# Split weights of experts 3 to 7 made by casting and accumulating DMAs, with the down products of experts 3 to 6 split too

## The chip, the cores and the metric

One Trainium2 chip, 8 cores, each with its own slice of the tokens and a full copy of the weights; the cores don't talk to each other. The metric is the device time of the slowest core in microseconds (us). TensorE is PE, VectorE DVE, ScalarE ACT, GpSimd POOL and SyncE SP.

## The reference

```python
mod = (silu(c) @ wmod).reshape(2, 6, 1, -1); sa, ca, ga, sb, cb, gb = ...   # ga, gb pushed away from 0
h = layernorm(x) * (1 + ca) + sa
x = x + ga * attention(h)            # segments of 4 tokens, 8 heads, D = 128
h = layernorm(x) * (1 + cb) + sb
# FFN: E = 8 experts, H = 128, F = 512
g = einsum('bsh,ehf->ebsf', h, w_gate); u = einsum('bsh,ehf->ebsf', h, w_up)
expert_out = einsum('ebsf,efh->ebsh', silu(g) * u, w_down)
cw = softmax(h @ w_router) * softmax(h @ w_gating / 0.1);  cw = cw / (sum(cw) + 1e-9)
x = x + gb * einsum('ebsh,bse->bsh', expert_out, cw)
```

x is (2, 1024, 128) in float32, so each core has 256 tokens (N = 256). All weights of the experts together are 6.3 MB in float32, 786 KB an expert.

## The kernel before

The first third (to 21 us of the span) is the modulation, the layer norm, the attention, the second layer norm and h2, its modulated output. The rest is the expert stage. It runs over 16 pairs p; a pair is two of the four 128-wide chunks of one expert's hidden layer, so expert e = p // 2. For each pair PE computes g (two chunks of 256 columns) and u, ACT takes silu of g, DVE multiplies it by u into `act_f` (`times`, L690), and PE multiplies that by the down weights into `e_ps`, LAG = 3 pairs later: in round p it does g and u of pair p and then the down product of pair p - 3. When an expert is whole, DVE weighs it by its gate (`take`, L697) and adds it (`add`, L705). Expert 7's weight is put into h2 beforehand (h2w), and its down product (L416, `down_last`) goes straight to the output layout. In rounds 5 to 8 PE also spreads the gate weights over the partitions (cwB, L584), which ACT copies out (L388).

There are two ways to multiply. Exact (`exact`, L423): float32, and every matmul stands in the trace as two instructions. Split (`three`, L428 to L430): with weights and input each as a rounded part (hi) and a rest (lo) in fp32r, three fp32r matmuls (w_lo by hi, w_hi by hi, w_hi by lo). Experts 0 to 2 are exact throughout; from expert 3 (FIRST_SPLIT, pair 6) on g and u are split; all down products are exact.

The split weights are made on the core: `split_to` on ACT rounds one 128x512 part w_raw into w_hi (L332), according to HI_AT, which says how many parts are done by the end of round p; each pass stands behind the silu (and the cwB copy) of that round. POOL then subtracts (`split_low`, L247). PE waits in `up_split` at the first pair of each expert for the part it needs.

Order of the queues: each engine works through its own list in program order and waits at the head of it. SP loads x, the attention's weights, and then all eight experts (L260), each with its semaphore. POOL's list is: masks and gate GA, ga_diag, the second rstd (which the second layer norm waits for), cb_one, gate GB, then the ten subtractions.

Of the kernel before, what the change touches and what calls it, by code (L numbers as in the profile page):

```python
# [23 lines left out]
F32 = mybir.dt.float32  # L24
# [29 lines left out]

LAG = 3
RING = 4
SPREAD = 10

FIRST_SPLIT = 3
HI_AT = {0: 1, 1: 2, 2: 3, 3: 4, 4: 5, 5: 6, 6: 7, 7: 8, 8: 9, 9: 10}  # L60

# [9 lines left out]
def adaln_block(nc, xs, mod_a, attn_qk, attn_v, late, experts, out_t):  # L71
# [13 lines left out]
    TH = TILES * HEADS  # L85
    GROUPS = 2 * TILES
    assert D == P and N == TILES * P

    with ExitStack() as ctx:
        def sb(name, shape, dt=F32):  # L90
            return ctx.enter_context(nc.sbuf_tensor(name, shape, dt))
# [4 lines left out]
        def sem(name):  # L96
            return ctx.enter_context(nc.semaphore(name))


        w_raw = sb("w_raw", [P, E, 3, F])  # L100
        w_hi = sb("w_hi", [P, E - FIRST_SPLIT, 2, F], F32R)
        w_lo = sb("w_lo", [P, E - FIRST_SPLIT, 2, F], F32R)
        x = sb("x", [P, N + N_COLS])
# [84 lines left out]
        x_in, mod_a_in, attn_qk_in, attn_v_in, late_in = sem("x_in"), sem("mod_a_in"), sem("attn_qk_in"), sem("attn_v_in"), sem("late_in")  # L188
        w_in = [sem(f"w_in{e}") for e in range(E)]
        stored = sem("stored")  # L190
# [21 lines left out]
        h2w_ready, h2w_hi_ready, h2w_lo_ready = sem("h2w_ready"), sem("h2w_hi_ready"), sem("h2w_lo_ready")  # L212
        h2_hi_ready, h2_lo_ready, w_hi_done, w_lo_done = sem("h2_hi_ready"), sem("h2_lo_ready"), sem("w_hi_done"), sem("w_lo_done")
        g_up, u_up, silu_done, act_done, down_up, last_up = (
            sem("g_up"), sem("u_up"), sem("silu_done"), sem("act_done"), sem("down_up"), sem("last_up"))
        part_done, acc_done, out_done = sem("part_done"), sem("acc_done"), sem("out_done")

# [24 lines left out]

        def split_low(eng, i):

            e, m = divmod(i, 2)
            eng.wait_ge(w_hi_done, i + 1)
            eng.tensor_tensor(w_lo[:, e, m, :], w_raw[:, e + FIRST_SPLIT, m, :], w_hi[:, e, m, :].bitcast(F32), ALU.subtract).then_inc(w_lo_done, 1)  # L247

        block = ctx.enter_context(nc.Block())

        @block.sync
        def _(sp):
            sp.dma_start(x[:, :], xs).then_inc(x_in, 16)
            sp.dma_start(attn_qk_sb[:, :], attn_qk).then_inc(attn_qk_in, 16)
            sp.dma_start(mod_a_sb[:, :], mod_a).then_inc(mod_a_in, 16)
            sp.wait_ge(attn_qk_in, 16)
            sp.dma_start(attn_v_sb[:, :], attn_v).then_inc(attn_v_in, 16)
            sp.dma_start(late_sb[:, :], late).then_inc(late_in, 16)
            for e in range(E):
                sp.dma_start(w_raw[:, e, :, :].rearrange("p m f -> p (m f)"), experts[e]).then_inc(w_in[e], 16)  # L260
            sp.wait_ge(out_done, 1)
            sp.dma_start(out_t[:, tile(0)], acc[:, tile(0)]).then_inc(stored, 16)
            sp.wait_ge(stored, 32)

        @block.gpsimd
        def _(pool):
# [13 lines left out]
            def gate(i):  # L280
# [42 lines left out]
        @block.scalar
        def _(act):
            parts = [0]

            def split_to(end):

                for i in range(parts[0], end):
                    e, m = divmod(i, 2)  # L330
                    act.wait_ge(w_in[e + FIRST_SPLIT], 16)
                    act.activation(w_hi[:, e, m, :], w_raw[:, e + FIRST_SPLIT, m, :], ACT.Copy).then_inc(w_hi_done, 1)  # L332
                parts[0] = max(parts[0], end)

            def silu(p):
# [42 lines left out]
            act.activation(h2[:, tile(1)], x2T_ps[1][:, 0:P], ACT.Identity, scale=cb_one[:, :], bias=raw_mods[:, SB:SB + 1]).then_inc(h2_by_act, 1)  # L378
            for p in range(PAIRS):
                if p == PE_AT["cwT"]:  # L380

                    act.wait_ge(cwT_up, 1)
                    act.activation(cwT[:, :], m_ps[0][0:2 * E, 0:N], ACT.Copy).then_inc(cwT_ready, 1)
                silu(p)
                i = p - PE_AT["cwB"]
                if 0 <= i < E // 2:
                    act.wait_ge(cwB_up, i + 1)
                    act.activation(cwB[:, 2 * i:2 * i + 2, :], m_ps[(i + 1) % 2][:, :].rearrange("p (e n) -> p e n", e=2),  # L388
                                   ACT.Copy).then_inc(cwB_ready, 1)
                split_to(HI_AT.get(p, 0))  # L390
# [12 lines left out]
        def _(pe):  # L403
# [20 lines left out]

            def three(out, e, m, chunk, moving):

                hi, lo = moving
                pe.matmul(out, w_lo[:, e - FIRST_SPLIT, m, tile(chunk)], hi[:, :], start=True, stop=False)  # L428
                pe.matmul(out, w_hi[:, e - FIRST_SPLIT, m, tile(chunk)], hi[:, :], start=False, stop=False)  # L429
                return pe.matmul(out, w_hi[:, e - FIRST_SPLIT, m, tile(chunk)], lo[:, :], start=False, stop=True)  # L430

            def up_split(p):
# [15 lines left out]
                pe.wait_ge(act_done, p - 1)
# [23 lines left out]
            def down(p):  # L472
# [98 lines left out]
            for p in range(PAIRS + LAG):  # L571
# [5 lines left out]
                if 0 <= i < E // 2:  # L577
# [19 lines left out]
        def _(dve):  # L597
# [87 lines left out]
            def times(p):  # L685
# [164 lines left out]
```

## Time and profile before

| | us |
|---|---|
| median of 3 runs (67.12 to 67.57) | 67.44 |
| the profiled execution | 67.41 |
| its span on core 7, the slowest | 65.3 |
| spans of the eight cores | 62.7 to 65.3 |
| PE busy / DVE / ACT / POOL | 59.8 / 31.7 / 25.1 / 21.9 |

Between the span (first to last instruction) and the execution's time lie 2.1 us. "Busy" counts instructions under way; those of PE overlap, so starts are the better measure of its rate. Rows of a timeline give start and length in us, engine, line, operation, output and inputs with their shapes, how many instructions were merged (x4), and in brackets the idle time before and who ended it.

### The profile page before, as it was taken

What the parts mean: (1) busy time and instruction counts of PE and PEld (TensorE: products, weight loads), DVE (VectorE), ACT (ScalarE), POOL (GpSimd) and SP (SyncE); (2) the same over time, 40 slices, a digit from 0 to 9 for tenths busy, and PEclk for the clock granted to TensorE, in tenths of its full rate; (3) what the DMA queues carried; (4) which work ended last, traced back from release to release, by engine and by line L of the source; (5) the groups of instructions that cost most, each with busy time, mean ns of one, the idle gap of its engine ahead of it and who ended that gap; (6) DMA issues with size and microseconds to landing.
All of it is one profiled execution on the core that took longest, in us unless ns stands there. A gap on an engine that the chain in (4) does not pass through costs nothing.

```text
span 65.3 us, 1054 instructions; the slowest of 8 cores (62.7 to 65.3 us)
## 1 busy us (share of the span) xinstructions
PE 59.8 (92%) x364; PEld 53.9 (83%) x364; DVE 31.7 (49%) x95; ACT 25.1 (38%) x50; POOL 21.9 (34%) x40
## 2 busy tenths in 40 slices
PE   3992999998998999999999999999999999999950
PEld 3982989997795888888878898989999999999940
DVE  1053052757364185987046523540890953648540
ACT  5300042346244248660098364666463123303000
POOL 4945800550037100005999926436720000000000
DMA  0718969999999999710000000000000000000002
GB/s 0 205 49 278 113 214 260 301 316 297 297 346 365 315 354 365 293 69 0 0 0 0 0 0 0 10 0 5 0 0 0 0 0 0 0 0 10 0 0 80
DMA packets 2165, 7.42 MB, mean 114 GB/s; under 512 B 240, under 2 KB 1008, under 8 KB 2160
## 3 DMA queue, kind: packets, MB, share of 16 engines
q1 hardware_dynamic: 2016, 7.29, 36.8%
q10 hardware_dynamic: 144, 0.07, 0.3%
q8 instruction: 3, 0.05, 0.3%
q14 instruction: 2, 0.02, 0.1%
HBM read 7.22 MB, written 0.13 MB: 113 GB/s over the span
## 4 chain that ended last, share of the span: by engine, by line
PE 79%; DMA 7%; DVE 5%; issue 2%; SPq 1%; POOL 1%; ACT 1%; DVEq 0%; ACTq 0%
PE e L423 20%; PE g L423 8%; PE u L423 8%; DMA mod_a_sb<-mod_a 7%; PE g L429 4%; PE g L428 4%; PE u L429 4%; PE u L430 4%; PE u L428 4%; PE g L430 4%; PE m L416 3%; PE m L584 3%; PE g L546 2%; PE m L525 2%; PE g L490 2%
## 5 line engine op out<-in xcount | busy, mean ns | idle before, releaser
L690 DVE TENSOR_TENSOR act_f<-silu_g,u 128x512 f32<-128x512 f32 x16 | 11.0, 685 | 14.2 <-PE u L430 10.2
L247 POOL TENSOR_TENSOR w_lo<-w_raw,w_hi 128x512 fp32r<-128x512 f32 x10 | 12.8, 1302 | 13.6 <-DVE h_lo L796 8.7
L339 ACT ACTIVATE silu_g<-g 128x512 f32<-128x512 f32 x16 | 9.5, 595 | 14.5 <-PE g L430 11.3
L423 PE MATMUL e<-act_f,w_raw 128*128 128x256 f32 x56 | 14.6, 386 | 0.0
L423 PEld LDWEIGHTS e<-act_f,w_raw 128*128 128x128 f32 x56 | 9.8, 189 | 1.4
L428 PE MATMUL g<-h_hi,w_lo 128*128 128x256 f32 x20 | 7.5, 373 | 0.0
L406 PE MATMUL m<-idle 128*128 128x128 f32 x28 | 6.0, 374 | 1.1 <-DVE idle L715 1.1
L423 PE MATMUL g<-h,w_raw 128*128 128x256 f32 x24 | 6.3, 383 | 0.2 <-ACT h L378 0.2
L406 PEld LDWEIGHTS m<-idle 128*128 128x128 f32 x28 | 5.4, 281 | 1.1 <-DVE idle L715 1.1
L423 PE MATMUL u<-h,w_raw 128*128 128x256 f32 x24 | 6.2, 382 | 0.0
L332 ACT ACTIVATE w_hi<-w_raw 128x512 fp32r<-128x512 f32 x10 | 6.2, 621 | 0.0
L429 PE MATMUL g<-h_hi,w_hi 128*128 128x256 f32 x20 | 5.6, 279 | 0.0
L430 PE MATMUL g<-h_lo,w_hi 128*128 128x256 f32 x20 | 5.6, 278 | 0.0
L423 PEld LDWEIGHTS g<-h,w_raw 128*128 128x128 f32 x24 | 4.4, 190 | 0.9 <-ACT h L378 0.4
L423 PEld LDWEIGHTS u<-h,w_raw 128*128 128x128 f32 x24 | 4.5, 190 | 0.6
L697 DVE SCALAR_TENSOR_TENSOR part<-e,gates,cwB 128x256 f32<-128x256 f32 x7 | 3.4, 480 | 2.5 <-PE e L423 2.2
L429 PE MATMUL u<-h_hi,w_hi 128*128 128x256 f32 x16 | 4.5, 279 | 0.0
L428 PE MATMUL u<-h_hi,w_lo 128*128 128x256 f32 x16 | 4.5, 278 | 0.0
L430 PE MATMUL u<-h_lo,w_hi 128*128 128x256 f32 x16 | 4.5, 278 | 0.0
L428 PEld LDWEIGHTS g<-h_hi,w_lo 128*128 128x128 f32 x20 | 3.8, 189 | 0.3
L429 PEld LDWEIGHTS g<-h_hi,w_hi 128*128 128x128 f32 x20 | 3.8, 189 | 0.3
L430 PEld LDWEIGHTS g<-h_lo,w_hi 128*128 128x128 f32 x20 | 3.8, 188 | 0.0
(154 smaller groups left out, 92.1 us busy)
## 6 DMA issues: line engine op xcount, KB each, us to landing
w_raw<-experts SPq DMA_DIRECT2D x8, 768.0 KB, 15.2
late_sb<-late SPq DMA_DIRECT2D x1, 264.0 KB, 3.3
attn_qk_sb<-attn_qk SPq DMA_DIRECT2D x1, 192.0 KB, 2.6
attn_v_sb<-attn_v SPq DMA_DIRECT2D x1, 192.0 KB, 2.9
x<-xs SPq DMA_DIRECT2D x1, 132.0 KB, 2.4
mod_a_sb<-mod_a SPq DMA_DIRECT2D x1, 128.0 KB, 4.3
out_t<-acc SPq DMA_DIRECT2D x1, 64.0 KB, 1.6
out_t<-acc ACTq DMA_DIRECT2D x1, 64.0 KB, 1.6
```

The source lines that it names most:

```text
L247: eng.tensor_tensor(w_lo[:, e, m, :], w_raw[:, e + FIRST_SPLIT, m, :], w_hi[:, e, m, :].bitcast(F32), ALU.subtract).then_inc(w_lo_done, 1)
L332: act.activation(w_hi[:, e, m, :], w_raw[:, e + FIRST_SPLIT, m, :], ACT.Copy).then_inc(w_hi_done, 1)
L339: act.activation(silu_g[:, p % 2, :], g_ps[p % 2][:, :], ACT.Silu).then_inc(silu_done, 1)
L406: pe.matmul(bank[:, 0:P], idle[:, :], idle[:, :], start=True, stop=True)
L416: last = pe.matmul(last_ps[t], w_raw[:, E - 1, 2, tile(first + c)], act_f[:, p % RING, c * N + t * P:c * N + (t + 1) * P], start=p == IN_P ...
L423: return pe.matmul(out, w_raw[:, e, m, tile(chunk)], moving, start=first, stop=end)
L428: pe.matmul(out, w_lo[:, e - FIRST_SPLIT, m, tile(chunk)], hi[:, :], start=True, stop=False)
L429: pe.matmul(out, w_hi[:, e - FIRST_SPLIT, m, tile(chunk)], hi[:, :], start=False, stop=False)
L430: return pe.matmul(out, w_hi[:, e - FIRST_SPLIT, m, tile(chunk)], lo[:, :], start=False, stop=True)
L584: last = pe.matmul(m_ps[(i + 1) % 2][:, c * N:(c + 1) * N], pick_r[:, 2 * i + c, :], cwT[:, :], start=True, stop=True)
L690: dve.tensor_tensor(act_f[:, p % RING, :], silu_g[:, p % 2, :], u_ps[p % 2][:, :], ALU.mult).then_inc(act_done, 1)
L697: dve.scalar_tensor_tensor(out=part[:, e % 2, :], in0=e_ps[e % 2][:, 0:N], scalar=gates[:, GB:GB + 1], in1=cwB[:, e, :], op0=ALU.mult, op1 ...
```

## The change

For experts 3 to 7 the raw weights are no longer loaded. POOL issues a DMA for each expert that casts float32 to fp32r on the way from HBM into w_hi, two of them after ga_diag and three after gate GB. ACT writes w_lo = -w_hi, part by part. When all parts of an expert are negated, POOL issues a DMA that adds the float32 weights from HBM to w_lo in place, which leaves the rest. PE waits for that DMA at the first pair of the expert. SP loads experts 0 to 2 and the down weights of expert 7 (w_last), which stay exact. The down products of experts 3 to 6 (pairs 6 to 13) are split as well: their weights are the third part of the same tiles, and their input is rounded by ACT (`high`, one pair late, ahead of the silu) and its rest is made by DVE (`low`, behind `times`). HI_AT now counts negated parts, 14 in all: three for each of experts 3 to 6, two for expert 7.

```diff
+EARLY_CASTS = 2
-HI_AT = {0: 1, 1: 2, 2: 3, 3: 4, 4: 5, 5: 6, 6: 7, 7: 8, 8: 9, 9: 10}
+HI_AT = {0: 1, 1: 2, 2: 3, 3: 5, 4: 6, 5: 7, 6: 8, 7: 9, 8: 10, 9: 11, 10: 13, 11: 14}
...
+    SPLITS = [(e, m) for e in range(FIRST_SPLIT, E) for m in range(3 if e < E - 1 else 2)]
+    SPLIT_PAIR = FIRST_SPLIT * PAIRS_E
...
-        w_raw = sb("w_raw", [P, E, 3, F])
-        w_hi = sb("w_hi", [P, E - FIRST_SPLIT, 2, F], F32R)
-        w_lo = sb("w_lo", [P, E - FIRST_SPLIT, 2, F], F32R)
+        w_raw = sb("w_raw", [P, FIRST_SPLIT, 3, F])
+        w_last = sb("w_last", [P, F])
+        w_hi = sb("w_hi", [P, E - FIRST_SPLIT, 3, F], F32R)
+        w_lo = sb("w_lo", [P, E - FIRST_SPLIT, 3, F], F32R)
...
@@ sync @@
-            for e in range(E):
+            for e in range(FIRST_SPLIT):
                 sp.dma_start(w_raw[:, e, :, :].rearrange("p m f -> p (m f)"), experts[e]).then_inc(w_in[e], 16)
+            sp.dma_start(w_last[:, :], experts[E - 1][:, 2 * F:3 * F]).then_inc(w_last_in, 16)
@@ gpsimd @@
+            def cast(e):
+                pool.dma_start(split_parts(w_hi, e), experts[e][:, 0:parts_of(e) * F]).then_inc(w_hi_in[e], 16)
...
             pool.tensor_tensor(ga_diag[:, :], ident[:, :], gates[:, 0:1].to_broadcast([P, D]), ALU.mult).then_inc(gate_ready, 1)
+            for e in range(FIRST_SPLIT, FIRST_SPLIT + EARLY_CASTS):
+                cast(e)
             rstd_of(1)
...
             gate(GB).then_inc(gb_ready, 1)
-            pool.wait_ge(cw_ready, 1)
-            pool.wait_ge(h2_lo_ready, 1)
-            for i in range(2 * (E - FIRST_SPLIT)):
-                split_low(pool, i)
+            for e in range(FIRST_SPLIT + EARLY_CASTS, E):
+                cast(e)
+            for e in range(FIRST_SPLIT, E):
+                pool.wait_ge(w_neg_done, min(len(SPLITS), 3 * (e - FIRST_SPLIT + 1)))
+                pool.dma_start(split_parts(w_lo, e), experts[e][:, 0:parts_of(e) * F], accum_op=ALU.add).then_inc(w_lo_in[e], 16)
@@ scalar @@
-            def split_to(end):
+            def negate_to(end):
                 for i in range(parts[0], end):
-                    e, m = divmod(i, 2)
-                    act.wait_ge(w_in[e + FIRST_SPLIT], 16)
-                    act.activation(w_hi[:, e, m, :], w_raw[:, e + FIRST_SPLIT, m, :], ACT.Copy).then_inc(w_hi_done, 1)
+                    e, m = SPLITS[i]
+                    act.wait_ge(w_hi_in[e], 16)
+                    act.activation(w_lo[:, e - FIRST_SPLIT, m, :], w_hi[:, e - FIRST_SPLIT, m, :].bitcast(F32), ACT.Copy, scale=-1.0).then_inc(w_neg_done, 1)
...
+            def high(p):
+                act.wait_ge(act_done, p + 1)
+                if p >= RING:
+                    act.wait_ge(down_up, p + 1 - RING)
+                act.activation(act_hi[:, p % RING, :], act_f[:, p % RING, :], ACT.Copy).then_inc(hi_done, 1)
...
             for p in range(PAIRS):
+                if SPLIT_PAIR < p <= IN_PARTS:
+                    high(p - 1)
...
@@ tensor, up_split @@
                 if p % PAIRS_E == 0:
-                    pe.wait_ge(w_lo_done, 2 * (e - FIRST_SPLIT) + 1)
+                    pe.wait_ge(w_lo_in[e], 16)
...
+            def down_split(p):
+                e, first = p // PAIRS_E, 2 * (p % PAIRS_E)
+                if p % PAIRS_E == 0:
+                    pe.wait_ge(part_done, e - 1)
+                pe.wait_ge(lo_done, p + 1 - SPLIT_PAIR)
+                for c in range(2):
+                    n = slice(c * N, (c + 1) * N)
+                    last = three(e_ps[e % 2][:, 0:N], e, 2, first + c, (act_hi[:, p % RING, n], act_lo[:, p % RING, n]),
+                                 p % PAIRS_E == 0 and c == 0, p % PAIRS_E == PAIRS_E - 1 and c == 1)
+                last.then_inc(down_up, 1)
...
-                if 0 <= p - LAG < IN_PARTS:
+                if 0 <= p - LAG < SPLIT_PAIR:
                     down(p - LAG)
+                elif SPLIT_PAIR <= p - LAG < IN_PARTS:
+                    down_split(p - LAG)
@@ vector @@
+            def low(p):
+                dve.wait_ge(hi_done, p + 1 - SPLIT_PAIR)
+                dve.tensor_tensor(act_lo[:, p % RING, :], act_f[:, p % RING, :], act_hi[:, p % RING, :].bitcast(F32), ALU.subtract).then_inc(lo_done, 1)
...
                 times(p)
+                if SPLIT_PAIR < p <= IN_PARTS:
+                    low(p - 1)
```

## Rows read from the trace of the kernel before

**Rows 1.** Page, part 4, the chain that ended last: shares of the span by engine

```profile
PE 79%; DMA 7%; DVE 5%; issue 2%; SPq 1%; POOL 1%; ACT 1%; DVEq 0%; ACTq 0%
```

**Rows 2.** Stretches of core 7; columns: length, busy time of engines, PEclk, DMA share, GB/s

```profile
3.00:6.00 3.00, 1.89 (x9) 1.59 (x8) 1.57 (x10) 0.20 (x1) 1.33 (x3) 1.00 0.47 147
...
15.00:18.00 3.00, 2.69 (x21) 2.23 (x20) 1.60 (x4) 1.10 (x3) 0.00 (x0) 1.00 0.99 301
...
24.00:27.00 3.00, 3.00 (x15) 2.64 (x15) 2.22 (x8) 2.03 (x5) 0.00 (x0) 1.00 0.99 344
27.00:30.00 3.00, 3.00 (x16) 2.64 (x15) 2.69 (x15) 1.62 (x3) 0.00 (x0) 1.00 0.25 103
...
51.02:59.25 8.23, 8.23 (x62) 7.89 (x61) 4.64 (x10) 2.27 (x4) 0.00 (x0) 1.00 0.00 0
```

**Rows 3.** Timeline of PE, pairs 10 and 13: start, length (us), engine, line, operation

```profile
46.46 0.47 PE L428 MATMUL g<-h_hi,w_lo 128*128 128x256 f32 x1
46.77 0.28 PE L429 MATMUL g<-h_hi,w_hi 128*128 128x256 f32 x1
...
48.07 1.02 PE L423 MATMUL e<-act_f,w_raw 128*128 128x256 f32 x4
48.74 0.47 PE L428 MATMUL g<-h_hi,w_lo 128*128 128x256 f32 x1
...
53.55 0.28 PE L429 MATMUL g<-h_hi,w_hi 128*128 128x256 f32 x1
...
54.80 1.02 PE L423 MATMUL e<-act_f,w_raw 128*128 128x256 f32 x4
```

**Rows 4.** Timeline of PE: first matmuls of pairs 6 and 8, last down products

```profile
35.48 0.47 PE L428 MATMUL g<-h_hi,w_lo 128*128 128x256 f32 x1
...
41.28 0.47 PE L428 MATMUL g<-h_hi,w_lo 128*128 128x256 f32 x1
...
60.98 1.95 PE L416 MATMUL m<-act_f,w_raw 128*128 128x128 f32 x16
```

**Rows 5.** Timeline of ACT

```profile
22.49 0.60 ACT L339 ACTIVATE silu_g<-g 128x512 f32<-128x512 f32 x1 [1.22 <-PE g L423]
22.99 0.62 ACT L332 ACTIVATE w_hi<-w_raw 128x512 fp32r<-128x512 f32 x1
...
26.89 0.62 ACT L332 ACTIVATE w_hi<-w_raw 128x512 fp32r<-128x512 f32 x1
...
33.41 0.61 ACT L332 ACTIVATE w_hi<-w_raw 128x512 fp32r<-128x512 f32 x1
...
41.10 0.62 ACT L332 ACTIVATE w_hi<-w_raw 128x512 fp32r<-128x512 f32 x1
...
47.56 0.60 ACT L339 ACTIVATE silu_g<-g 128x512 f32<-128x512 f32 x1 [1.16 <-PE g L430]
```

**Rows 6.** Timeline of DVE around pairs 9 and 11

```profile
45.99 0.69 DVE L690 TENSOR_TENSOR act_f<-silu_g,u 128x512 f32<-128x512 f32 x1 [2.21 <-PE u L430]
46.59 0.48 DVE L697 SCALAR_TENSOR_TENSOR part<-e,gates,cwB 128x256 f32<-128x256 f32 x1
...
51.66 0.42 DVE L705 TENSOR_TENSOR acc<-acc,part 128x256 f32<-128x256 f32 x1
```

**Rows 7.** Timeline of POOL

```profile
13.63 0.40 POOL L312 TENSOR_TENSOR ga_diag<-ident,gates 128x128 f32<-128x128 f32 x1
19.07 0.73 POOL L270 TENSOR_TENSOR rstd<-var_eps,minus_half 128x2 f32<-128x2 f32 x1 [5.05 <-DVE var_eps L620]
...
21.22 0.19 POOL L287 TENSOR_TENSOR gates<-gate_abs,gate_sign 128x1 f32<-128x1 f32 x1
30.13 7.62 POOL L247 TENSOR_TENSOR w_lo<-w_raw,w_hi 128x512 fp32r<-128x512 f32 x6 [8.72 <-DVE h_lo L796]
```

**Rows 8.** Timeline of SP's queue: the eight expert loads

```profile
4.70 5.24 SPq L260 DMA_DIRECT2D w_raw<-experts  x8
```

**Rows 9.** Page, part 6, transfers: KB each, median us from issue to landing

```profile
out_t<-acc ACTq DMA_DIRECT2D x1, 64.0 KB, 1.6
```

More of the change, by code:

```diff
@@ L169, in adaln_block @@
         silu_g = sb("silu_g", [P, 2, 2 * N])
+        act_hi = sb("act_hi", [P, RING, 2 * N], F32R)
+        act_lo = sb("act_lo", [P, RING, 2 * N], F32R)
         act_f = sb("act_f", [P, RING, 2 * N])
@@ L188, in adaln_block @@
         x_in, mod_a_in, attn_qk_in, attn_v_in, late_in = sem("x_in"), sem("mod_a_in"), sem("attn_qk_in"), sem("attn_v_in"), sem("late_in")
-        w_in = [sem(f"w_in{e}") for e in range(E)]
+        w_in = [sem(f"w_in{e}") for e in range(FIRST_SPLIT)]
         stored = sem("stored")
@@ L212, in adaln_block @@
         h2w_ready, h2w_hi_ready, h2w_lo_ready = sem("h2w_ready"), sem("h2w_hi_ready"), sem("h2w_lo_ready")
-        h2_hi_ready, h2_lo_ready, w_hi_done, w_lo_done = sem("h2_hi_ready"), sem("h2_lo_ready"), sem("w_hi_done"), sem("w_lo_done")
+        h2_hi_ready, h2_lo_ready, w_neg_done = sem("h2_hi_ready"), sem("h2_lo_ready"), sem("w_neg_done")
         g_up, u_up, silu_done, act_done, down_up, last_up = (
             sem("g_up"), sem("u_up"), sem("silu_done"), sem("act_done"), sem("down_up"), sem("last_up"))
+        w_hi_in = {e: sem(f"w_hi_in{e}") for e in range(FIRST_SPLIT, E)}
+        w_lo_in = {e: sem(f"w_lo_in{e}") for e in range(FIRST_SPLIT, E)}
+        w_last_in = sem("w_last_in")
+        hi_done, lo_done = sem("hi_done"), sem("lo_done")
         part_done, acc_done, out_done = sem("part_done"), sem("acc_done"), sem("out_done")
@@ L241, in adaln_block, with split_parts, parts_of @@
         v_blocks = (2, 1, 3, 0)
-        def split_low(eng, i):
-            e, m = divmod(i, 2)
-            eng.wait_ge(w_hi_done, i + 1)
-            eng.tensor_tensor(w_lo[:, e, m, :], w_raw[:, e + FIRST_SPLIT, m, :], w_hi[:, e, m, :].bitcast(F32), ALU.subtract).then_inc(w_lo_done, 1)
+        def split_parts(buf, e):
+            return buf[:, e - FIRST_SPLIT, 0:parts_of(e), :].rearrange("p m f -> p (m f)")
+        def parts_of(e):
+            return 3 if e < E - 1 else 2
         block = ctx.enter_context(nc.Block())
@@ L325, in _ @@
             parts = [0]
-            def split_to(end):
+            def negate_to(end):
                 for i in range(parts[0], end):
-                    e, m = divmod(i, 2)
-                    act.wait_ge(w_in[e + FIRST_SPLIT], 16)
-                    act.activation(w_hi[:, e, m, :], w_raw[:, e + FIRST_SPLIT, m, :], ACT.Copy).then_inc(w_hi_done, 1)
+                    e, m = SPLITS[i]
+                    act.wait_ge(w_hi_in[e], 16)
+                    act.activation(w_lo[:, e - FIRST_SPLIT, m, :], w_hi[:, e - FIRST_SPLIT, m, :].bitcast(F32), ACT.Copy, scale=-1.0).then_inc(w_neg_done, 1)
                 parts[0] = max(parts[0], end)
+            def high(p):
[3 more added lines that the diff above has]
+                act.activation(act_hi[:, p % RING, :], act_f[:, p % RING, :], ACT.Copy).then_inc(hi_done, 1)
             def silu(p):
@@ L389, in _ @@
                                    ACT.Copy).then_inc(cwB_ready, 1)
-                split_to(HI_AT.get(p, 0))
+                negate_to(HI_AT.get(p, 0))
                 if p == 1:
@@ L412, in down_last @@
                     pe.wait_ge(cwB_ready, E // 2)
+                    pe.wait_ge(w_last_in, 16)
                 pe.wait_ge(act_done, p + 1)
@@ L415, in down_last @@
                     for c in range(2):
-                        last = pe.matmul(last_ps[t], w_raw[:, E - 1, 2, tile(first + c)], act_f[:, p % RING, c * N + t * P:c * N + (t + 1) * P],
+                        last = pe.matmul(last_ps[t], w_last[:, tile(first + c)], act_f[:, p % RING, c * N + t * P:c * N + (t + 1) * P],
                                          start=p == IN_PARTS and c == 0, stop=p == PAIRS - 1 and c == 1)
@@ L423, in exact, with three @@
                 return pe.matmul(out, w_raw[:, e, m, tile(chunk)], moving, start=first, stop=end)
-            def three(out, e, m, chunk, moving):
+            def three(out, e, m, chunk, moving, first=True, end=True):
                 hi, lo = moving
-                pe.matmul(out, w_lo[:, e - FIRST_SPLIT, m, tile(chunk)], hi[:, :], start=True, stop=False)
-                pe.matmul(out, w_hi[:, e - FIRST_SPLIT, m, tile(chunk)], hi[:, :], start=False, stop=False)
-                return pe.matmul(out, w_hi[:, e - FIRST_SPLIT, m, tile(chunk)], lo[:, :], start=False, stop=True)
+                pe.matmul(out, w_lo[:, e - FIRST_SPLIT, m, tile(chunk)], hi, start=first, stop=False)
+                pe.matmul(out, w_hi[:, e - FIRST_SPLIT, m, tile(chunk)], hi, start=False, stop=False)
+                return pe.matmul(out, w_hi[:, e - FIRST_SPLIT, m, tile(chunk)], lo, start=False, stop=end)
             def up_split(p):
@@ L436, in up_split @@
                 if p % PAIRS_E == 0:
-                    pe.wait_ge(w_lo_done, 2 * (e - FIRST_SPLIT) + 1)
+                    pe.wait_ge(w_lo_in[e], 16)
                 pe.wait_ge(silu_done, p - 1)
                 for c in range(2):
-                    last = three(g_ps[p % 2][:, c * N:(c + 1) * N], e, 0, first + c, (h2_hi, h2_lo))
+                    last = three(g_ps[p % 2][:, c * N:(c + 1) * N], e, 0, first + c, (h2_hi[:, :], h2_lo[:, :]))
                 last.then_inc(g_up, 1)
-                moving = (h2_hi, h2_lo)
+                moving = (h2_hi[:, :], h2_lo[:, :])
                 if p >= IN_PARTS:
                     pe.wait_ge(h2w_lo_ready, 1)
-                    moving = (h2w_hi, h2w_lo)
-                if p % PAIRS_E == 0:
-                    pe.wait_ge(w_lo_done, 2 * (e - FIRST_SPLIT) + 2)
+                    moving = (h2w_hi[:, :], h2w_lo[:, :])
                 pe.wait_ge(act_done, p - 1)
```

## Prediction

> **What bounds the kernel now.** I read the page's chain first: TensorE has 79% of it [rows 1]. The table of stretches then shows where: from 24 us on PE is busy for all of every stretch until its last matmuls, at a granted clock of 1.00 [rows 2]. So the expert stage (35.48 us, where pair 6 starts, to the end of the last down products that start at 60.98 [rows 4]) is a pure sum of matmuls: one taken away shortens the kernel, and one that must wait for its weights lengthens it by the whole wait. The same table shows the DMA share at 0.99 until 27 us, then 0.25: now the expert weights have all landed by about 29 us, before the first split pair, and the low parts are made on the core, ahead of need. The timelines of PE, ACT, DVE and POOL give the instant at which each part is made, and page part 6 the transfers.
>
> I write T6, T8, ... for the start of pair 6, 8, ...: T6 = 35.48 and T8 = 41.28 [rows 4], T10 = 46.46, T11 = 48.74 [rows 3].
>
> **What it removes.** (a) In the down products of pairs 6 to 13 four exact matmul instructions become six fp32r ones. From pair 10's second matmul (46.77) to its down product (48.07) eleven fp32r matmuls take 1.30 us, 0.118 each; the pair takes 48.74 - 46.46 = 2.28, which leaves 2.28 - 12 x 0.118 = 0.86 for the four exact ones [rows 3]. Six at 0.118 are 0.71: 0.15 us saved. Three pairs later eleven take 54.80 - 53.55 = 1.25, 0.114 each: 0.18 saved. Two pairs at 0.15 and six at 0.18: **1.4 us off**. (b) POOL's ten subtractions go (six took 7.62 us, 1.27 each [rows 7]); PE waited for none, so nothing.
>
> **ACT and DVE in the new rhythm** of 18 x 0.116 = 2.1 us. ACT: silu, rounding and negation, each 0.50 from start to start (22.49 to 22.99 [rows 5]), 1.5 to 2.0. DVE: the product takes 0.60 (45.99 to 46.59 [rows 6]); the new low part of 128x512 is not in the trace: between the 0.42 of a 128x256 sum with both inputs in SBUF [rows 6] and POOL's 1.27; I take 0.65. With 0.95 every second pair for weighing and adding, 1.7 on average. Both fit below 2.1. At the upper end DVE would need 2.35, 0.25 too much in about seven pairs, 1.8 us in all; for the range. The rounding of pair p-1 stands ahead of the silu of pair p on ACT, but it can start when DVE is done at 46.59 and take 0.50, and the silu starts at 47.56 [rows 5, 6]: hidden. The low part is asked for only two pairs later: hidden.
>
> **The casts.** POOL issues two ahead of its second rstd, which stands on the chain to h2. It is free from 14.03 to 19.07 [rows 7], so two issues cost nothing up to 2.5 us each; eight SP issues of an expert took 5.24, 0.65 each [rows 8]. The other three follow the GB gate at 21.4. The bytes are those of before, 786 KB an expert at 344 GB/s [rows 2], 2.3 us; the queues carry SP's last loads until about 18, so expert 3 lands near 20.5, before ACT's first negation at 22.99 [rows 5], and all are in by about 29.5. At the plain rate: nothing. No row shows a casting DMA; at half the rate it is the third rival below.
>
> **The low parts, which decide.** Before, they needed one ACT pass and one POOL pass of 1.27. Now the third negation of an expert releases a DMA that reads 786 KB of HBM and of the tile and writes the tile, and PE waits for its landing at the expert's first matmul. Here is the time from the last negation to need, taking the rounding's slots of before, which the diff keeps for these parts up to p = 8:
> - expert 3: p = 2, done 26.89 + 0.62 = 27.51; needed at T6: **8.0 us**.
> - expert 4: p = 4, done 33.41 + 0.61 = 34.02; needed at T8: **7.3 us**.
> - expert 5: p = 7, done 41.10 + 0.62 = 41.72; needed at T10, which (a) brings to 46.31: **4.6 us**.
> - expert 6: p = 10, after its silu: the silu starts 1.10 after T10 (47.56), the negation 0.50 later and takes 0.62, so T10 + 2.2; needed two pairs on, T10 + 4.2: **2.0 us**.
> - expert 7: p = 11, done T11 + 2.2; needed three pairs on: **4.1 us**, and more if pair 12 has waited.
>
> What the DMA takes, L, no row shows; I build it. Fixed part: the 64 KB store lands 1.6 us after its issue [rows 9], about 1.4 without its 0.2 of transfer. Transfer: 786 KB at 344 GB/s is 2.3 once, 4.6 if the two inputs share the read side. Issue from POOL: 0.4 above SP's. Bound below: 1.4 + 2.3 = **3.7**. Bound above: one POOL pass of 1.3 for the issue and 301 GB/s, the rate of 15 to 18 us [rows 2], for both streams, 1.4 + 5.2 + 1.3 = **7.9**. I take 1.4 + 4.6 + 0.4 = **6.4**, since an accumulation has two inputs to fetch. Then:
> - experts 3 and 4: 6.4 below 8.0 and 7.3, no wait (the last casts may still hold the queue until 29.5, which ends near 35.1, just in time).
> - expert 5: 6.4 - 4.6 = **1.8** on PE.
> - expert 6: 6.4 - 2.0 = **4.4**. It is not hidden by the first wait, as its negation follows a silu that follows pair 10's matmuls.
> - expert 7: 512 KB, whose 3.1 of transfer come behind expert 6's landing at T10 + 8.6: T10 + 11.7; needed at T10 + 8.6 + 4.1 = 12.7: hidden.
>
> Sum: -1.4 + 1.8 + 4.4 = **+4.8 us**. Against the profiled execution's 67.41 that is 72.2; its time is 0.03 from the median of 67.44, so 72.2 too. With L from 5.2 to 7.9 its own range is -1.4 + 0.6 + 3.2 = +2.4 to -1.4 + 0.6 + 3.3 + 5.9 = +8.4 (0.6 for expert 4): 69.8 to 75.8.
>
> **Rivals.**
> - **The accumulation is as quick as a plain load** (no slower than before). L = 3.7: expert 5 in time, expert 6 costs 1.7, so +0.3, 67.7. It decides at -1.4 + (L - 2.0) below 0.7, so L below 4.1. For it: these DMAs are nearly alone on the engines, whose share is 0.25 and falling from 27 us [rows 2]. Against it: the second input. The Trainium skill (DMA: Bandwidth & Descriptors, Anatomy of one DMA) fits a GpSimd-issued DMA as 2.0 us plus its bytes at 436 GB/s: by an estimate from that page L is 3.8 and the time 67.8; no row here shows such a DMA. Chance 0.17. That it ends over 1% faster needs the expert 6 wait below 0.7, L below 2.7, under my bound; with what I have not seen, 0.06.
> - **The casts are slow.** At half the rate, 172 GB/s, 3.7 MB take 22 us from about 16, to 38. If one queue serves POOL's transfers in order, expert 3's accumulation starts then and lands at 38 + 4.6 + 1 = 43.6, 8.1 after T6; with the waits of experts 5 and 6, 67.4 - 1.4 + 8.1 + 6.2 = 80.3; with L = 3.7 it is 41.3, 5.8 after T6, and 67.4 - 1.4 + 5.8 + 1.7 = 73.5. Nothing in the profile speaks for it, nor can it rule it out. Chance 0.15.
> - **The wait costs the clock.** The longest idle of PE in the trace is in the stretch 3 to 6 us, 1.1 us, and the clock stayed at 1.00, the 2.4 GHz level [rows 2]; a wait of 4.4 is outside what it shows. At 1.2 GHz each matmul takes twice as long; behind pair 12 some 12 us of matmuls are left, so it costs between 0 and 12; if the low level lasted as long as the wait, 4.4 us would do 2.2 us of work: 74.4. The Trainium skill (TensorE: Matmul & The Clock Gate, HAM oscillation) tells of gaps after which the low clock returns: by that rule the price is not nothing. Chance 0.15.
>
> **How the numbers follow.** Forecast 0.47, quick accumulation 0.17, slow casts 0.15, lost clock 0.15, faster 0.06. The predicted time is the forecast's 72.2. The range leaves out the faster case and most of the slow casts: 67.4 to 77.0, 0.8 of the chance. About 1% (0.7 us) can be told from no change here: faster 0.06, within 1% 0.15, slower 0.79.
>
> **What would show it.** Right: PE idle ahead of w_lo matmuls (the first of the three products in `three`) at pairs 10 and 12, about 1.8 and 4.4 us, released by the w_lo DMA; none at pairs 6, 8 and 14; down matmuls start to start at 0.12; w_lo DMAs 6.4 us from issue to landing. Wrong: landing in 3.7 (quick), a wait at pair 6 or ACT idle ahead of its first negation (slow casts), PEclk below 1.00 after pair 12 (clock), DVE without idle time in pairs 9 to 14 (DVE is the bound). If the landings are early, everything after (a) falls away and the time is 66.

## The result and the profile after

The changed kernel takes **79.3 us** (median of 4 runs, 77.95 to 81.26) against 67.31 before: ratio 1.161, interval 1.152 to 1.171. The forecast was 72.2 with a range up to 77.0: the right sign, less than half of the size. The ratios here and below leave out executions that lie over 1.5% above the fastest of their kernel or in which one die ran slower: this one rests on 78.44 and 77.95 us (79.3 / 67.31 would be 1.178). The profiled execution is the longest of the four, 81.26 us; core 0 is its slowest.

From the page of the changed kernel (the granted clock has a row of its own now, as it is no longer 1.00 throughout; the chain's shares answer to [rows 1]):

```profile
span 79.3 us, 1105 instructions; the slowest of 8 cores (71.7 to 79.3 us)
...
PEclk9999999999999999999555899997589555799999
...
PE 59%; DMA 23%; DVE 5%; issue 5%; ACT 3%; SPq 1%; POOL 1%; DVEq 0%; ACTq 0%
...
w_hi<-experts POOLq DMA_DIRECT2D x4, 768.0 KB, 7.8
w_lo<-experts POOLq DMA_DIRECT2D x4, 768.0 KB, 7.6
```

DMA now has 23% of the chain, and 18 of these 23 are the accumulating DMA. In the row of the clock a 5 is half speed, the 1.2 GHz level: there are three such places.

The table of stretches for core 0, cut at the starts and ends of its waits (columns as in [rows 2]):

```profile
35.51:37.03 1.52, 0.16 (x2) 0.03 (x1) 0.74 (x2) 0.25 (x1) 0.00 (x0) 1.00 0.68 65
37.03:45.80 8.77, 8.77 (x37) 7.62 (x37) 1.79 (x3) 3.50 (x7) 0.00 (x0) 0.61 0.40 82
45.80:51.01 5.21, 5.21 (x38) 4.76 (x36) 2.80 (x6) 4.31 (x8) 0.85 (x1) 1.00 0.59 89
51.01:53.29 2.28, 0.16 (x3) 0.01 (x1) 1.94 (x5) 0.63 (x1) 0.00 (x0) 1.00 0.72 146
53.29:59.17 5.88, 5.88 (x36) 5.83 (x36) 1.80 (x3) 3.58 (x7) 0.86 (x2) 0.71 0.18 15
59.17:63.55 4.38, 0.16 (x3) 0.00 (x1) 1.93 (x5) 0.63 (x1) 0.85 (x1) 0.76 1.00 201
63.55:70.00 6.45, 6.45 (x37) 6.45 (x38) 1.80 (x3) 1.82 (x3) 0.00 (x0) 0.63 0.28 56
```

Three stretches in which PE does next to nothing (waits ahead of pairs 6, 10 and 12) are each followed by one in which it is busy throughout, but at a mean clock of 0.61, 0.71 and 0.63. What these cost can be read off, since each holds two pairs: 8.77 us for pairs 6 and 7, which took 41.28 - 35.48 = 5.80 before [rows 4]; 5.88 and 6.45 for two pairs of 2.12 (experiment e13 below). That is 3.0 + 1.6 + 2.2 = **6.8 us** lost to the clock, beside 1.5 + 2.3 + 4.4 = **8.2 us** in which PE waits. Less 1.1 for the shorter down products (e13) this is 13.9; core 0's span grew by 79.3 - 65.2 = 14.1.

The waits as the view of waits on PE has them, core 0; "issue" is the wait at pair 6, where the profile saw nobody:

```profile
PE g L456 <- DMA w_lo<-experts: 6.3, 2, 4.2
PE g L456 <- issue: 1.4, 1, 1.4
```

All eight cores have the waits ahead of pairs 10 (1.5 to 2.9 us) and 12 (3.0 to 5.0), and all have a mean clock below 1.00. They differ most in the wait at pair 6 and what came after it:

```profile
core 0: 79.3 us, clock 0.892
core 1: 72.5 us, clock 0.953
...
core 5: 71.7 us, clock 0.976
```

The kernel's time is that of the slowest core. Of this execution it is the one core whose clock fell after pair 6 too. The same account for the other seven gives 1.6 to 3.3 us lost to the clock; on core 3 (76.3 us of span) about 9.2 us are waits and 2.9 clock. In the executions of 78.44 and 77.95 us the slowest core is of that kind, with a clock of 0.955 and a span of 76.5 and 76.0.

### The profile page after: what moved, and what is told of

Read it like the earlier page. It is cut to its first block, busy times and chain, and to the rows that moved or that the text cites. A ratio compares the mean times of both kernels' runs of the same rounds, so it can differ in the third digit from the quotient of the medians.

```text
span 79.3 us, 1105 instructions; the slowest of 8 cores (71.7 to 79.3 us)
## 1 busy us (share of the span) xinstructions
PE 66.5 (84%) x380; PEld 60.2 (76%) x380; DVE 35.8 (45%) x103; ACT 31.6 (40%) x62; POOL 16.4 (21%) x40
## 4 chain that ended last, share of the span: by engine, by line
PE 59%; DMA 23%; DVE 5%; issue 5%; ACT 3%; SPq 1%; POOL 1%; DVEq 0%; ACTq 0%
DMA w_lo<-experts 18%; PE g L451 7%; PE u L451 7%; PE e L451 6%; DMA mod_a_sb<-mod_a 5%; PE g L456 4%; PE g L458 3%; PE g L457 3%; PE u L456 3%; PE u L457 2%; PE u L458 2%; PE m L444 2%; PE g L583 2%; PE m L562 2%; PE e L456 2%
## 5 line engine op out<-in xcount | busy, mean ns | idle before, releaser
L456 PEld LDWEIGHTS g<-h_hi,w_lo 128*128 128x128 f32 x20 | 4.9, 243 | 8.6 <-DMA w_lo<-experts 6.8
L340 POOL DMA_DIRECT2D w_lo<-experts x5 | 4.3, 866 | 32.7 <-ACT w_lo L351 32.7
L351 ACT ACTIVATE w_lo<-w_hi 128x512 fp32r<-128x512 f32 x14 | 8.5, 621 | 0.0
L451 PE MATMUL e<-act_f,w_raw 128*128 128x256 f32 x24 | 7.5, 441 | 0.0
L458 PE MATMUL g<-h_lo,w_hi 128*128 128x256 f32 x20 | 6.7, 334 | 0.0
L358 ACT ACTIVATE act_hi<-act_f 128x512 fp32r<-128x512 f32 x8 | 5.0, 626 | 3.1 <-DVE act_f L729 3.1
L451 PEld LDWEIGHTS e<-act_f,w_raw 128*128 128x128 f32 x24 | 4.7, 212 | 1.2 <-issue 0.2
L734 DVE TENSOR_TENSOR act_lo<-act_f,act_hi 128x512 fp32r<-128x512 f32 x8 | 5.5, 685 | 0.0
L456 PE MATMUL e<-act_hi,w_lo 128*128 128x256 f32 x16 | 5.0, 314 | 0.0
L457 PE MATMUL e<-act_hi,w_hi 128*128 128x256 f32 x16 | 5.0, 313 | 0.0
```

Source lines behind the costliest of these rows:

```text
L340: pool.dma_start(split_parts(w_lo, e), experts[e][:, 0:parts_of(e) * F], accum_op=ALU.add).then_inc(w_lo_in[e], 16)
L351: act.activation(w_lo[:, e - FIRST_SPLIT, m, :], w_hi[:, e - FIRST_SPLIT, m, :].bitcast(F32), ACT.Copy, scale=-1.0).then_inc(w_neg_done, 1)
L358: act.activation(act_hi[:, p % RING, :], act_f[:, p % RING, :], ACT.Copy).then_inc(hi_done, 1)
L451: return pe.matmul(out, w_raw[:, e, m, tile(chunk)], moving, start=first, stop=end)
L456: pe.matmul(out, w_lo[:, e - FIRST_SPLIT, m, tile(chunk)], hi, start=first, stop=False)
L457: pe.matmul(out, w_hi[:, e - FIRST_SPLIT, m, tile(chunk)], hi, start=False, stop=False)
```

## The experiments

All ratios are to the kernel before, run beside it on the same chip.

**e5 and e11, the changed kernel again.** No edit; on two chips, as partners of the runs there.

> The changed kernel as it is, on the same chip as the runs beside it, so that they have a partner. Every theory expects 78 to 80 us again; waits ahead of pairs 10 and 12 of 2 and 4 us, and a clock of 0.95 as a mean on most cores.

> The changed kernel as it is, as the partner of e10 and e12 on one chip: 78 to 80.

Measured: 80.1 us, ratio 1.163 (1.154 to 1.172), and 77.8, ratio 1.164 (1.158 to 1.171). The loss is the same in all three measurements.

**e2, earlier negations.**

```diff
-HI_AT = {0: 1, 1: 2, 2: 3, 3: 5, 4: 6, 5: 7, 6: 8, 7: 9, 8: 10, 9: 11, 10: 13, 11: 14}
+HI_AT = {0: 1, 1: 2, 2: 3, 3: 6, 4: 8, 5: 9, 6: 11, 7: 12, 8: 13, 9: 14}
```

> The changed kernel with the negations done up to two rounds earlier (HI_AT 3, 6, 8, 9, 11, 12, 13, 14 at the end of rounds 2 to 9), so that expert 5's last negation falls in round 5 and expert 6's in round 8. Theory A (each wait is the time from last negation to need, against about 7.5 us of DMA): waits of pairs 10 and 12 go to nearly nothing, only those of pairs 6 and 8 are left; 68 to 71 us. Rival C (the DMA engines are the bound, the order of the issues does not matter): 76 or more.

Measured: 67.41 us, ratio 1.015 (0.992 to 1.039), a little better than theory A's 68 to 71. One table of numbers takes away all but the wait of pair 6 (0.6 to 1.4 us on five cores; one core waits 0.2 at pair 12). So the 12 us are the distance between the last negation and the need for it, with all that follows from it. Rival C, the engines as the bound, is out: the bytes are the same.

**e4, no accumulation, and e12, SP's plain path.**

```diff
-                pool.dma_start(split_parts(w_lo, e), experts[e][:, 0:parts_of(e) * F], accum_op=ALU.add).then_inc(w_lo_in[e], 16)
+                pool.dma_start(split_parts(w_lo, e), experts[e][:, 0:parts_of(e) * F]).then_inc(w_lo_in[e], 16)   # e4
+                sp.dma_start(split_parts(w_spare, e), experts[e][:, 0:parts_of(e) * F]).then_inc(w_lo_in[e], 16)  # e12
```

> The changed kernel with the low tiles written by a plain casting DMA from the same weights, at the same place and with the same waits, in place of the accumulating one; what is left out is the subtraction, so w_lo holds the rounded weights. Theory E (the second input, the tile itself, halves the rate: 4.6 of 7.5 us are transfer): landing 5 us or less after issue, waits of pairs 10 and 12 about 0.5 and 2.5, no lower clock, 70 to 72 us. Rival F (the path of POOL's DMAs, its issue and its cast, is what is slow): landing as before, 7 us, and 78 us.

> The changed kernel with each accumulating DMA replaced by a plain one of the same bytes that SP issues on the same negation, into a tile of its own; PE waits for it as before. Left out: w_lo is only the negated rounded part. With e4 this splits the landing time. Theory H (POOL's path costs 1 us or more over SP's): landing 4 us, no wait at pair 10, 1.9 at pair 12, 68 to 69 us. Rival F' (the path costs nothing, only the second input does): landing 5.2 as in e4, 71 to 72.

Measured: e4 71.62 us, ratio 1.086 (1.073 to 1.098); e12 68.87 beside a kernel before at 67.12 (no interval). The transfers of e4, and after them those of e12 (columns: count, KB, median us from issue to landing):

```profile
w_lo<-experts POOLq DMA_DIRECT2D x4, 768.0 KB, 5.4
```

```profile
w_spare<-experts SPq DMA_DIRECT2D x4, 768.0 KB, 5.4
```

These are the slowest core's medians; over the other cores e4's lie at 4.6 to 5.6 and e12's at 4.3 to 5.4. Against 7.6 with the accumulation: the second input costs about 2.2 us; theory E holds in its landings and waits, though not in its "no lower clock" (seven of eight cores at 0.973 to 0.976), and F is out. e12 came out at theory H's time, with 1.7 to 2.4 us of wait at pair 12 where e4 has 2.4 to 3.2. These medians hold transfers that share the engines with the casts; for the wait at pair 12 only expert 6's counts. On core 6 of each, two negations of which the first completes expert 6, the issue, and PE's start of pair 12; e4 first:

```profile
45.49 1.14 ACT L351 ACTIVATE w_lo<-w_hi 128x512 fp32r<-128x512 f32 x2
46.41 0.53 POOL L340 DMA_DIRECT2D w_lo<-experts  x1 [6.48 <-ACT w_lo L351]
51.07 0.39 PE L456 MATMUL g<-h_hi,w_lo 128*128 128x256 f32 x1 [2.58 <-DMA w_lo<-experts]
```

```profile
45.70 1.14 ACT L352 ACTIVATE w_lo<-w_hi 128x512 fp32r<-128x512 f32 x2
46.35 2.68 SPq L276 DMA_DIRECT2D w_spare<-experts  x2
50.66 0.38 PE L457 MATMUL g<-h_hi,w_lo 128*128 128x256 f32 x1 [1.96 <-DMA w_spare<-experts]
```

POOL's issue begins 0.92 us after the start of the negations, SP's 0.65, and PE goes on after 5.58 and 4.96. Over the eight cores that is 5.4 to 6.0 against 4.7 to 5.3. So for this transfer POOL's path, with its cast, costs about 0.5 us over SP's. That is theory H's direction at half its size, and it accounts for most of the 0.7 us by which e12's waits are shorter.

**e1, e6 and e10, idle matmuls in the waits.** The lines of e10; e1 has {10: 10, 12: 20}, e6 {6: 5, 10: 12, 12: 28}.

```diff
-                if p % PAIRS_E == 0:
-                    pe.wait_ge(w_lo_in[e], 16)
                 pe.wait_ge(silu_done, p - 1)
+                warm({6: 5, 10: 10, 12: 23}.get(p, 0), g_ps[p % 2])
+                if p % PAIRS_E == 0:
+                    pe.wait_ge(w_lo_in[e], 16)
```

> The changed kernel with idle matmuls put ahead of the waits of pairs 10 and 12 (10 and 20 calls, about 2.2 and 4.3 us of work, inside the waits of 2 to 5 us). All data and weights are as in the changed kernel. Theory A (waits for the accumulating DMAs, and on top of them a lower clock after each wait): the waits stay, the clock stays at 1.00 behind pairs 10 and 12, and the time falls from 79 to about 75. Rival B (the clock costs nothing, all 12 us are waits or slower transfers): the time stays at 78 to 80.

> The changed kernel with idle matmuls ahead of the waits of pairs 6 (5 calls), 10 (12) and 12 (28), about 1.1, 2.6 and 6 us, so that no core is left idle for more than about a microsecond. Where a core's wait is shorter than that, the idle matmuls cost it the rest. Theory A (a part of the loss is the lower clock after a wait): every core at 1.00 and the slowest at least 2 us shorter than the changed kernel beside it, 76 or less. Rival B (slower transfers alone set the end): within 1 us of the changed kernel.

> The changed kernel with 5, 10 and 23 calls of idle matmuls (1.1, 2.2 and 5.0 us) ahead of the waits of pairs 6, 10 and 12, between e1 and e6. Theory A (low clock costs a core 2 to 7 us): all cores at 1.00, median core 72 to 73, slowest 75, 77 us, with the changed kernel beside it at 79 to 80. Rival B: no difference to the changed kernel beside it.

Measured: e1 79.01 us beside 67.05, no gain in the slowest core although six of eight cores of its profiled execution kept a clock of 0.998 or more and had spans of 70.5 to 72.6 (after: 71.7 to 79.3). The other two still waited 2.2 us behind their idle matmuls, fell to 0.977 and had spans of 75.7 and 75.6. e6: 77.72, ratio 1.151 (1.146 to 1.156), beside e5's 1.163 on the same chip, short of theory A's 76 or less; in its profiled execution all cores stand at 0.99 or more, the matmuls outlasted most waits, and spans are 73.5 to 76.0. e10: 76.64, ratio 1.139 (1.133 to 1.146), beside e11's 1.164 on the same chip: 1.7 us won, and in its profiled execution all eight cores at 1.00, with this left of the waits on its slowest core:

```profile
PE g L456 <- DMA w_lo<-experts: 1.2, 2, 0.8
```

So PE's idleness is what sets the low clock off, and it costs, but filling the waits wins far less in the slowest core than theory A of e1 had it (4 us). One reason can be seen: at pairs 10 and 11 the slow matmuls run while expert 6's DMA is under way, so that part is given back as a longer wait at pair 12. The other: expert 6's landing took 7.6 to 8.2 us in e10 against 6.6 to 7.4 in e11 (cores 1, 3, 5 and 7), for which I have no cause.

**e3, the split down products alone**, in the kernel before; ACT rounds and POOL subtracts 14 parts in place of 10, nothing goes by DMA. The core of the edit:

```diff
+                elif SPLIT_PAIR <= p - LAG < IN_PARTS:
+                    down_split(p - LAG)
...
-            for i in range(2 * (E - FIRST_SPLIT)):
+            for i in range(len(SPLITS)):
                 split_low(pool, i)
```

> The kernel before with one part of the change alone: the down products of experts 3 to 6 are split, and the weights' third parts are rounded on ACT and subtracted on POOL like the others, with the changed kernel's order of parts. No casting or accumulating DMA. Theory A (the split down products take 1.4 us off PE, and ACT and DVE keep up): 66.0 us, ratio 0.98. Rival D (ACT's rounding ahead of the silu, or the low part on DVE beside POOL's subtractions, becomes the bound): 67.5 or more.

Measured: 69.29 us, ratio 1.047 (1.027 to 1.067), 2 us slower where 1.4 less was expected. Its timeline of DVE, and then of POOL:

```profile
45.36 0.69 DVE L720 TENSOR_TENSOR act_f<-silu_g,u 128x512 f32<-128x512 f32 x1 [1.41 <-PE u L445]
45.97 1.72 DVE L725 TENSOR_TENSOR act_lo<-act_f,act_hi 128x512 fp32r<-128x512 f32 x1
...
48.12 1.42 DVE L740 TENSOR_TENSOR acc<-acc,part 128x256 f32<-128x256 f32 x1
49.46 1.51 DVE L839 TENSOR_TENSOR h2w<-h,cwB 128x256 f32<-128x256 f32 x1
...
56.87 0.68 DVE L725 TENSOR_TENSOR act_lo<-act_f,act_hi 128x512 fp32r<-128x512 f32 x1
```

```profile
45.85 1.29 POOL L253 TENSOR_TENSOR w_lo<-w_raw,w_hi 128x512 fp32r<-128x512 f32 x1 [0.48 <-ACT w_hi L339]
47.97 2.72 POOL L253 TENSOR_TENSOR w_lo<-w_raw,w_hi 128x512 fp32r<-128x512 f32 x2 [0.83 <-ACT w_hi L339]
```

DVE's low part takes 0.68 when POOL is idle and 1.72 beside a POOL subtraction; one sum of 128x256 takes 1.42 in place of 0.42 (another, at 35.41, only 0.57). The low part of 1.72 ends at 47.69, 0.55 behind the subtraction (47.14), as if it had stood still until POOL was done. The product act_f, which reads one of its inputs from PSUM, keeps its 0.69 in the middle of eight subtractions:

```profile
29.51 10.10 POOL L253 TENSOR_TENSOR w_lo<-w_raw,w_hi 128x512 fp32r<-128x512 f32 x8 [8.73 <-DVE h_lo L833]
32.97 0.69 DVE L720 TENSOR_TENSOR act_f<-silu_g,u 128x512 f32<-128x512 f32 x1 [3.00 <-issue]
```

The Trainium skill (SBUF — State Buffer, Who interferes with whom) says that a VectorE instruction with two SBUF inputs contends with a GpSimd instruction that reads SBUF; by that rule this trace is as it should be. On all cores PE waits for the result:

```profile
PE e L443 <- DVE act_lo L725: 1.1, 1, 1.1
PE e L443 <- DVE part L732: 0.8, 1, 0.8
PE u L443 <- DVE act_f L720: 0.7, 1, 0.7
```

Rival D holds, in its half on DVE. The two parts of the change belong together: the down split is worth something only once POOL's subtractions are gone, which I had priced at nothing.

**e7, earlier negations and all casts first**: e2's HI_AT and `EARLY_CASTS = 5`.

> The kernel of early negations with all five casts issued ahead of the second rstd as well. Theory A (the wait of pair 6 that is left there comes from casts that the first accumulation stands behind): that wait goes, no wait is left, and the time is that of a stream of matmuls, 67.2 - 1.4 = 65.8 us. Rival G (five issues at 0.57 us hold the second rstd, or casts take the queue from the last plain loads): the first expert stage starts later, 67 or more.

Measured: 66.82 us, ratio 0.990 (0.986 to 0.994), 1.0 off theory A's 65.8. In the profiled execution four of eight cores still waited 0.3 to 1.5 us at pair 6 or 12, and in two of six runs one core stood at a clock of 0.949 and the time at 68.9 to 69.0. Such a core (core 4 of the profiled execution), from its first split matmul on:

```profile
35.19:43.97 8.78, 8.78 (x37) 7.62 (x37) 1.80 (x3) 4.02 (x8) 0.00 (x0) 0.61 0.75 146
43.97:55.00 11.03, 11.03 (x88) 10.63 (x87) 7.91 (x16) 8.29 (x15) 1.75 (x2) 1.00 0.74 117
```

A wait of 1.5 us at pair 6 was followed by 8.78 us for two pairs of 5.80: 3.0 us, twice the wait. Theory A's step "the casts ahead of it are the cause" was half right at best: expert 3's accumulation still landed too late with the casts in earlier.

**e13, expert 3's negation a round earlier, and three casts ahead of the second rstd** in place of e7's five: the version with no wait.

```diff
-EARLY_CASTS = 2
+EARLY_CASTS = 3
-HI_AT = {0: 1, 1: 2, 2: 3, 3: 5, 4: 6, 5: 7, 6: 8, 7: 9, 8: 10, 9: 11, 10: 13, 11: 14}
+HI_AT = {0: 1, 1: 3, 2: 4, 3: 6, 4: 8, 5: 9, 6: 11, 7: 12, 8: 13, 9: 14}
```

> The changed kernel with three casts ahead of the second rstd and with expert 3's last negation in round 1 (HI_AT 1, 3, 4, 6, 8, 9, 11, 12, 13, 14 at the end of rounds 0 to 9), so that its accumulation is issued about 1.3 us earlier than in e7. Theory A (the wait of 0.5 to 1.5 us that e7 has on four cores at pair 6 goes, and with it the stretch at half clock that cost its core 4 3.2 us): no wait of over 0.3 us on any core, all clocks 1.00, 66.5 us and no run at 69. Rival I (the accumulation's landing is set by the casts and SP's loads that are in the queue then, not by its issue): pair 6 waits as in e7, some runs at 69.

Measured: **66.33 us**, ratio 0.992 (0.987 to 0.997), 12 runs from 65.84 to 66.58. No core waits for w_lo, all clocks are 1.00 in the profiled execution, no run is near 69. The accumulating DMAs are no quicker (8.7 us at the median), only early enough: on core 4 expert 3's is issued 8.9 us ahead of pair 6 and lands after 8.6; on e7's core 4 it was issued 7.5 us ahead of its need and landed after 8.9. Over the cores it lands after 8.1 to 9.2 us here and 7.0 to 8.9 in e7, so the moved casts made no DMA quicker: the earlier issue is what counts, and rival I is out. It is a near thing: on cores 0, 1 and 5 the landing leaves 0.1 us or less to spare. It beats the changed kernel by 13 us and the one before by 0.8%. Its timeline of PE on core 4:

```profile
35.38 0.47 PE L456 MATMUL g<-h_hi,w_lo 128*128 128x256 f32 x1
...
48.51 0.28 PE L456 MATMUL g<-h_hi,w_lo 128*128 128x256 f32 x1
...
50.63 0.28 PE L456 MATMUL g<-h_hi,w_lo 128*128 128x256 f32 x1
...
59.81 1.95 PE L444 MATMUL m<-act_f,w_last 128*128 128x128 f32 x16
```

From pair 6 to the last down products it takes 59.81 - 35.38 = 24.43 us, where before it took 60.98 - 35.48 = 25.50 [rows 4]: **1.1 us** is what the split down products give. A pair takes 50.63 - 48.51 = 2.12, 18 matmuls at 0.118.

**e8 and e9, exact down products in e7.** e8 loads their weights anew, 1 MB more by SP; e9 takes down weights that are on the core already.

```diff
-                    last = three(e_ps[e % 2][:, 0:N], e, 2, first + c, (act_hi[:, p % RING, n], act_lo[:, p % RING, n]), ...
+                    last = pe.matmul(e_ps[e % 2][:, 0:N], w_raw[:, e % FIRST_SPLIT, 2, tile(first + c)], act_f[:, p % RING, n], ...
```

> The kernel of e7 with the down products of experts 3 to 6 exact again: SP loads their float32 weights too (1 MB more), ACT's rounding and DVE's low part are left away. Theory A (the split saves 0.15 to 0.18 us a pair once DVE is free of POOL): 1.4 us longer than e7, about 67.2. Rival (the split gains nothing as ACT and DVE hold it up): equal to e7 or shorter.

> The kernel of e7 with the four exact matmul instructions a pair in the down products of experts 3 to 6, nothing more loaded: they take the down weights of experts 0 to 2 that are on the core, so what is left out is the right weights. ACT's rounding and DVE's low part stay. Theory A (0.15 to 0.18 us a pair, eight pairs): 1.4 us longer than e7's 0.990 of the kernel before, so about 68.2 at a before of 67.4. Rival (the split gains nothing, the gain of e7 has another source): the same as e7, 66.8.

Measured: e8 74.39 us, ratio 1.103. Its time tells nothing of the matmuls: the added loads stand in the same DMA engines as the casts, expert 3's low part is late on every core (2.5 to 4.0 us), and the clock falls to 0.91 to 0.98 on seven of eight:

```profile
PE g L458 <- issue: 2.4, 1, 2.4
```

e9: 67.32 us where 68.2 was expected, ratio 1.012 (1.004 to 1.020), 2.3% over e7's 0.990, or 1.5 us. That size is uncertain, as e7 ran on another chip: by the plain medians (67.32 beside 67.12, 66.82 beside 67.40) it is 1.2%, 0.8 us. The traces are the cleaner measure. On core 3 of e9, which has no wait:

```profile
34.65 0.47 PE L456 MATMUL g<-h_hi,w_lo 128*128 128x256 f32 x1
...
60.14 1.95 PE L444 MATMUL m<-act_f,w_last 128*128 128x128 f32 x16
```

That is 25.49 us, where e7's core 3, without a wait as well, has 59.87 - 35.44 = 24.43: 1.1 us. Theory A holds in kind; the size is 1.1, not 1.4.

## Why the prediction was wrong

- **That PE is the bound and each wait counts in full**: right. e13 against the changed kernel is 13 us by the place of a few negations and one cast.
- **Where the waits are**: right for pairs 10 and 12. Predicted 1.8 and 4.4 us; on core 0 2.3 and 4.4, over the cores 1.5 to 2.9 and 3.0 to 5.0. The step that expert 6's wait isn't hidden by expert 5's held. Expert 7 didn't wait, as forecast. That core 0 has the very 4.4 at pair 12 is luck: its DMA landed 1.4 us later than forecast (7.8), and pairs 10 and 11 at the low clock took 5.88 us in place of 4.24 and so gave 1.6 back. Core 7, with these two pairs at full clock, waited 4.7 for a landing of 6.8.
- **L = 6.4**: too small. With nothing ahead of them the accumulations landed 6.6 to 7.8 us after issue. The transfer at half rate was right. Expert 5's DMA on core 0, cut where its bytes start and end:

```profile
46.53:48.00 1.47, 1.47 (x12) 1.20 (x10) 0.71 (x2) 0.82 (x2) 0.85 (x1) 1.00 0.00 0
48.00:52.50 4.50, 3.17 (x22) 2.86 (x22) 2.85 (x6) 3.38 (x6) 0.00 (x0) 1.00 1.04 175
52.50:53.29 0.79, 0.00 (x1) 0.01 (x1) 0.48 (x2) 0.00 (x0) 0.00 (x0) 1.00 0.03 0
```

Its bytes take 4.5 us (forecast 4.6). The fixed part was mis-sized: 1.4 from the 64 KB store and 0.4 for POOL, 1.8 us in all, where 1.47 + 0.79 = 2.3 are measured here. On core 4, with a landing of 7.5, the bytes begin 2.5 us after the issue and take 4.3; what delays them is open. The 0.4 for POOL, for which the prediction shows no row, comes out near 0.5 by e4 against e12. The Trainium skill (DMA: Bandwidth & Descriptors, Anatomy of one DMA), which the quick rival cites, gives by an estimate 3.8 us for a GpSimd-issued DMA of these bytes; e4's casting one measured 4.6 to 5.6, and the measurement decides.

- **"Experts 3 and 4: no wait"**: wrong. "Just in time" was left without a price. Expert 3's DMA took 9.3 us on core 0, issued while the casts were landing, and six cores waited 0.7 to 1.4 us at pair 6; three waited 0.3 to 0.7 at pair 8.
- **The clock as a rival at 0.15, and at nothing in the sum**: on core 0 this is the step that failed most. It isn't another way for the kernel to go; it follows from the waits of the forecast itself and belonged into its sum. It struck all eight cores: it cost core 0 6.8 us and the others 1.6 to 3.3, of which the forecast held none and the rival 2.2. On core 3, closer to the usual slowest core, the clock's 2.9 and the 3.0 by which the waits (9.2 against 6.2) were too small weigh about the same. My only evidence, an idle 1.1 us at full clock [rows 2], said nothing on waits of 2 to 5. The rule of the Trainium skill that was cited beside it (TensorE: Matmul & The Clock Gate) spoke for it, and the trace agrees that the low clock returns after idleness.
- **The slowest of eight**: the sum was made for one core. Waits that differ by 1 us, and a clock that falls after one and not after the next, spread the spans from 62.7 to 65.3 before to 71.7 to 79.3; the time is that of the worst.
- **The casts at the plain rate**: right in what it was used for: on core 0 all casts were down by about 32 us (7.1 to 10.0 us after issue), some 2 us later than the 29.5 forecast, and ACT never waited at round 0. The slow casts rival is out.
- **1.4 us off PE**: right in kind; 1.1 in e13's trace and between e7 and e9. The 0.114 a matmul from pair 13 on didn't carry over: the split pairs run at 0.118 throughout, so each of those pairs gives 0.11 (2.23 to 2.12) in place of 0.18. **DVE at 0.65 for its low part**: 0.60 from start to start. **POOL's subtractions at nothing**: wrong as a price for the pair of changes, by e3.

The whole for core 0: 65.2 of span before, waits 8.2, clock 6.8, split down products -1.1: 79.1 of 79.3.

## What to carry to other kernels

Where a wait on PE enters a sum, the time at the lower clock that follows it enters the same sum, and the sum is for the unluckiest core. A DMA that replaces work on the core moves the deadline of whatever releases it ahead by its whole landing time: here 7 to 9 us, three to four pairs, and the cure was to release it earlier, not to make it quicker. A part that makes another engine busier can depend on the part that frees that engine from contention; try them apart, but judge them together.

## What had not been expected of the hardware

- Waits of the same length have costs of 0 and 3 us. In one execution (e5) core 3 waited 1.36 us at pair 6 and ran the next two pairs at a clock of 1.00; core 7 waited 1.32 and ran them at a mean of 0.61:

```profile
35.03 0.36 PE L456 MATMUL g<-h_hi,w_lo 128*128 128x256 f32 x1 [1.36 <-issue]
...
41.03 0.38 PE L456 MATMUL g<-h_hi,w_lo 128*128 128x256 f32 x1
```

```profile
37.36 0.36 PE L456 MATMUL g<-h_hi,w_lo 128*128 128x256 f32 x1 [1.32 <-issue]
...
46.13 0.47 PE L456 MATMUL g<-h_hi,w_lo 128*128 128x256 f32 x1
```

  That is 6.00 us against 8.77. What decides between them no run here shows.
- An accumulating DMA of 786 KB into SBUF runs at 175 to 201 GB/s and lands after 6.6 to 7.8 us (8 to 9.3 beside casts or other accumulations); a casting one from POOL lands after 4.6 to 5.6, a plain one from SP after 4.3 to 5.4 (medians by core).
- Two VectorE operands in SBUF beside a GpSimd subtraction: 1.72 us in place of 0.68.
